# Output projection and MLP of a transformer block in split fp32r passes, with weights streamed in, and the loop over the lots written out

### What does this kernel compute?

```python
def _L1_cond_ref(x, timestep_embed, ...):     # DIM 256, H 16, DH 128, MLP 1024
    x1 = _ln(x) * (1.0 + scale1) + shift1
    qkv = (x1 @ qkv_w + qkv_b).reshape(Bc, Tc, 3, H, DH)
    ...
    attn_out = jnp.einsum('bhts,bshd->bthd', attn, v).reshape(Bc, Tc, INNER)
    attn_out = attn_out @ out_w + out_b
    x = x + gate1 * attn_out
    x2 = _ln(x) * (1.0 + scale2) + shift2
    h = jax.nn.gelu(x2 @ ffn_w1 + ffn_b1, approximate=False)
    x = x + gate2 * (h @ ffn_w2 + ffn_b2)
    return x
```

### What was edited?

The output projection and both MLP layers become split products of three fp32r passes, as q, k and v were. Their weights are split too (40 pieces in place of 24, now the high part by ScalarE and the low part by GpSimd, two pieces in each of the last 20 GRU steps) and are loaded again for each lot: the output weights of a quad into one buffer, each half of the MLP into a place of the ring. The activations need a low part as well: VectorE makes it for each head of the attention output and each of the 8 hidden tiles, and ScalarE takes GELU of a hidden tile twice (once rounded to fp32r, once in float32). The MLP goes in two halves of 4 hidden tiles, with the next lot's first steps between them. The loops over the lots are written out.

```diff
 # TensorE
+            def sum_split(ps, narrow, wide, first, final):
+                for k, (n, w) in enumerate(((0, 0), (1, 0), (0, 1))):
+                    last = mm(ps[:, :], narrow(n), wide(w), start=(first and k == 0), stop=(final and k == 2))
+                return last
             def project_out(s, q):
+                pe.wait_ge(out_in.sem, out_in.at(s, 16 * (q + 1)))
                 for h in range(QUAD):
                     ring1.wait_emptied(pe, s, "o", QUAD * q + h)
                     for c in range(C):
-                        last = mm(y_bank[c][:, :], w_out[:, QUAD * q + h, c * P:(c + 1) * P], oT[:, h, :],
-                                  start=(q == 0 and h == 0), stop=(q == QUADS - 1 and h == QUAD - 1))
+                        at = h % 2 * D + c * P
+                        last = sum_split(y_bank[c], lambda n: w_out[:, h // 2, n, at:at + P], lambda n: split[:, h, n, :],
+                                         q == 0 and h == 0, q == QUADS - 1 and h == QUAD - 1)
...
+            def second_layer(s, m):
+                pe.wait_ge(h_ready2.sem, h_ready2.at(s, m + 1))
+                for c in range(C):
+                    last = sum_split(y_bank[c], lambda n: f2_part(m, c, n), lambda w: split[:, m % HALF, w, :], m == 0, m == 2 * HALF - 1)
...
             def mlp(s, ahead):
+                pe.wait_ge(unit_in[0].sem, unit_in[0].at(s, 48))
+                banks = [begin(ring1, s, "h", m) for m in range(HALF)]
+                for c in range(C):
+                    pe.wait_ge(xm2_high_ready.sem, xm2_high_ready.at(s, c + 1))
+                    for m in range(HALF):
+                        for n in range(2):
+                            mm(banks[m][:, :], f1_part(m, c, n), xm2_high[:, c, :], start=(c == 0 and n == 0), stop=False)
...
+                for m in range(2):
+                    second_layer(s, m)
                 if ahead is not None:
                     lead_tokens(ahead)
+                for m in range(2, HALF):
+                    second_layer(s, m)
...
+                for m in range(HALF, 2 * HALF):
+                    ps = begin(ring1, s, "h", m)
                     for c in range(C):
+                        last = sum_split(ps, lambda n: f1_part(m, c, n), lambda w: (xm2_low if w else xm2_high)[:, c, :], c == 0, c == C - 1)
+                    last.then_inc(ring1.filled_sem, 1)
+                if ahead is not None:
+                    lead_features(ahead)
+                for m in range(HALF, 2 * HALF):
+                    second_layer(s, m)
 # ScalarE
+            def hidden(s, m):
+                if m >= HALF:
+                    act.wait_ge(f2_used.sem, f2_used.at(s, m - HALF + 1))
+                ps = ring1.wait_filled(act, s, "h", m)
+                act.activation(split[:, m % HALF, 0, :], ps[:, :], ACT.Gelu, bias=column("ffn_b1", m)).then_inc(h_high_ready.sem, 1)
+                act.activation(hT[:, m, :], ps[:, :], ACT.Gelu, bias=column("ffn_b1", m)).then_inc(ring1.emptied_sem["act"], 1)
 # VectorE
+            def lower_outputs(s, q, part):
+                for h in (QUAD * q + k for k in part):
+                    dve.wait_ge(o_high_ready.sem, o_high_ready.at(s, h + 1))
+                    dve.scalar_tensor_tensor(split[:, h % QUAD, 1, :], ring1.bank("o", h)[:, :], column("qkv_b", 2 * H + h),
+                                             split[:, h % QUAD, 0, :].bitcast(F32), ALU.add, ALU.subtract).then_inc(ring1.emptied_sem["dve"], 1)
+            def lower_hidden(s, m):
+                ring1.wait_emptied(dve, s, "h", m)
+                dve.tensor_tensor(split[:, m % HALF, 1, :], hT[:, m, :], split[:, m % HALF, 0, :].bitcast(F32), ALU.subtract).then_inc(h_ready2.sem, 1)
...
                         widen(r, q)
+                        lower_outputs(s, q, (0, 1))
                         shifted(ring_of(r), r, q, 1, prob2, two)
+                        lower_outputs(s, q, (2, 3))
 # SyncE, in each lot
+                ring1.wait_filled(sp, s, "s", 0)
+                unit(2)
+                sp.wait_ge(oT_used.sem, oT_used.at(s, 1))
+                unit_out(1)
+                unit(3)
+                sp.wait_ge(oT_used.sem, oT_used.at(s, 2))
+                unit_out(2)
+                unit_half(0)
...
+                    unit_out(0)
+                    sp.wait_ge(f2_used.sem, f2_used.at(s, HALF))
                     unit(0)
 # all engines
-            with pe.Fori(1, LOTS - 1) as s:
+            for s in range(1, LOTS - 1):
                 lot(s, s - 1, s + 1)
```

More of the change, by code:

```diff
@@ L47 @@
 UNIT = PARTS * C
-PIECES = QUADS * UNIT
+QKV_PIECES = QUADS * UNIT
+OUT_PIECES = H * D // PIECE
+HALF = 4
+HALF_PIECES = C + HALF * D // PIECE
+PIECES = QKV_PIECES + OUT_PIECES + 2 * HALF_PIECES
+SLOTS = 4
 DT, EPSILON, ALPHA, BETA, CLAMP = 0.01, 0.08, 0.7, 0.8, 20.0
@@ L129, in first_fills @@
             fills += qk(q + 1)
-        fills += [("o", QUAD * q + h, "act") for h in range(QUAD)]
+        fills += [("o", QUAD * q + h, "dve") for h in range(QUAD)]
         if q < QUADS - 1:
@@ L133, in first_fills @@
     fills += [("y", 0, "dve"), ("y", 1, "dve"), ("m2", 0, "dve"), ("m2", 1, "dve")]
-    fills += [("h", m, "act") for m in range(MLP // P)]
-    return fills + [("xin", 0, "act"), ("xin", 1, "act"), ("m1", 0, "dve"), ("m1", 1, "dve")]
+    fills += [("h", m, "act") for m in range(HALF)] + [("xin", 0, "act"), ("xin", 1, "act")]
+    return fills + [("h", m, "act") for m in range(HALF, 2 * HALF)] + [("m1", 0, "dve"), ("m1", 1, "dve")]
+LEAD_FILLS = 4 + HALF
 def second_fills():
@@ L240, in build @@
         xm_high, xm_low = sb("xm_high", [P, C, LOT], F32R), sb("xm_low", [P, C, LOT], F32R)
-        w_out = sb("w_out", [P, H, D])
-        w_f1 = sb("w_f1", [P, C, MLP])
-        w_f2 = sb("w_f2", [P, MLP // P, D])
+        xm2_high, xm2_low = sb("xm2_high", [P, C, LOT], F32R), sb("xm2_low", [P, C, LOT], F32R)
+        w_out = sb("w_out", [P, QUAD * D // PIECE, 2, PIECE], F32R)
+        split = sb("split", [P, SLOTS, 2, PIECE], F32R)
         w_qkv2 = sb("w_qkv2", [P, C, 3 * D])
@@ L360, in build @@
         fills1, fills2 = first_fills(), second_fills()
-        ring1 = Ring(fills1, bank[0:4], sem("filled1").sem, {w: sem(w + "_emptied1").sem for w in ("act", "dve")}, lead=4)
+        ring1 = Ring(fills1, bank[0:4], sem("filled1").sem, {w: sem(w + "_emptied1").sem for w in ("act", "dve")}, lead=LEAD_FILLS)
         ring2 = Ring(fills2, bank[6:8], sem("filled2").sem, {w: sem(w + "_emptied2").sem for w in ("act", "dve")})
@@ L399, in build, with split_at @@
         block = ctx.enter_context(nc.Block())
+        FIRST_SPLIT = T - PIECES // 2
+        def split_at(t):
+            return range(2 * (t - FIRST_SPLIT), 2 * (t - FIRST_SPLIT) + 2) if t >= FIRST_SPLIT else ()
         X_PAIRS = T // 2
@@ L457, in _ @@
[L457 to L467, removed]
-                    unit(0)
-                    unit(1)
@@ L470, in _ @@
[L470 to L482, removed]
+                    plain_part(q // 2, (q % 2 * PARTS + part) * C * PIECE, w_src[:, :, at_col:at_col + PIECE], PIECE)
@@ new lines, in piece_out, with pieces_sent @@
+            def piece_out(n):
+                sp.wait_ge(low_split.sem, n + 1)
+                sp.dma_start(w_parts[:, n, :, :], split[:, n % SLOTS, :, :].bitcast(F32)).then_inc(split_sent[n % SLOTS].sem, 16)
+            def pieces_sent(n):
+                for k in range(SLOTS):
+                    sp.wait_ge(split_sent[k].sem, 16 * len(range(k, n, SLOTS)))
+            def unit(q):
+                qk = 2 * C
+                sp.dma_start(w_ring[:, q % 2, 0:qk, :, :].bitcast(F32), w_parts[:, q * UNIT:q * UNIT + qk, :, :]).then_inc(unit_in[q % 2].sem, 16)
+                sp.dma_start(w_ring[:, q % 2, qk:UNIT, :, :].bitcast(F32), w_parts[:, q * UNIT + qk:(q + 1) * UNIT, :, :]).then_inc(unit_v_in[q % 2].sem, 16)
@@ new lines, in unit_half, with unit_out @@
+            def unit_half(half):
+                at = QKV_PIECES + OUT_PIECES + half * HALF_PIECES
+                sp.dma_start(w_ring[:, half, 0:HALF_PIECES, :, :].bitcast(F32), w_parts[:, at:at + HALF_PIECES, :, :]).then_inc(unit_in[half].sem, 16)
+            def unit_out(q):
+                n = OUT_PIECES // QUADS
+                at = QKV_PIECES + q * n
+                sp.dma_start(w_out[:, :, :, :].bitcast(F32), w_parts[:, at:at + n, :, :]).then_inc(out_in.sem, 16)
+            for n in range(2 * UNIT):
+                piece_out(n)
@@ new lines, in _ @@
+            plain_part(2, 0, A["L1_cond_out_w"].rearrange("(h p) n -> p h n", p=P), D)
+            plain_half(2, H * D, 0)
+            for n in range(2 * UNIT, QKV_PIECES):
+                piece_out(n)
+            plain_half(3, 0, 1)
+            pieces_sent(2 * UNIT)
+            for n in range(QKV_PIECES, PIECES):
+                piece_out(n)
+                k = n - QKV_PIECES
+                if k < 2 * UNIT:
```

(137 more changed lines are left out.)

78 lines of the change are left out of this document (39 added, 39 removed).

### Where does the old version spend its time?

One profiled execution on the slowest core, in us unless ns is written; L12 is line 12 of the kernel. 1 busy time (PEld: TensorE's weight loads), 2 busy tenths in 40 slices (PEclk: granted clock), 3 DMA queues, 4 the chain that ended last, 5 costly groups with the idle time before them and its releaser, 6 DMA issues.

```text
span 1977.5 us, 37629 instructions
## 1 busy us (share of the span) xinstructions
PE 1851.7 (94%) x14599; PEld 1387.3 (70%) x14599; DVE 1052.3 (53%) x2447; ACT 814.5 (41%) x1764; POOL 402.6 (20%) x333
## 2 busy tenths in 40 slices
PE   6999699899999999999998999999999996699998
PEld 6999676477567757765775677477657752499998
DVE  3445322453635545554536455445645454688887
ACT  2444343253334334333443343353334421167776
POOL 0265300040003004001400120040004003033333
PEclk9999899899999999999999999999999997699999
DMA  9225133022112301310311113013103000000000
GB/s 336 96 95 223 43 129 128 0 112 82 65 41 89 123 7 66 129 65 2 128 65 65 66 65 129 1 65 129 65 1 129 1 9 0 1 15 18 20 17 23
DMA packets 22575, 140.39 MB, mean 71 GB/s; under 512 B 1964, under 2 KB 9864, under 8 KB 17800
## 3 DMA queue, kind: packets, MB, share of 16 engines
q1 hardware_dynamic: 22408, 138.07, 17.9%
HBM read 120.90 MB, written 17.17 MB: 70 GB/s over the span
## 4 chain that ended last, share of the span: by engine, by line
issue 56%; PE 26%; POOL 12%; DVE 4%; DMA 1%; ACT 1%; SPq 0%; POOLq 0%; DVEq 0%; ACTq 0%
PE bank L731 7%; POOL rstd L553 7%; PE bank L680 4%; PE bank L670 4%; PE bank L782 3%; POOL arena L606 2%; PE bank L775 1%; PE bank L804 1%; POOL arena L593 1%; POOL arena L602 1%; PE bank L741 1%; DMA arena<-in_L_cond_ada_w 1%; POOL arena L573 1%; PE bank L842 1%; PE bank L821 1%
## 5 line engine op out<-in xcount | busy, mean ns | idle before, releaser
L1046 ACT ACTIVATE arena<-bank,col 128x512 f32<-128x512 f32 x448 | 307.4, 689 | 469.0 <-PE bank L731 311.9
L731 PE MATMUL bank<-xm_high,w_ring 128*128 128x512 f32 x1024 | 331.9, 399 | 4.0 <-DVE xm_low L1386 4.0
L553 POOL TENSOR_TENSOR rstd<-spread,minus_half 128x4 f32<-128x4 f32 x24 | 24.3, 1011 | 1111.9 <-DVE spread L1319 956.2
L782 PE MATMUL bank<-arena,w_out 128*128 128x512 f32 x512 | 228.3, 598 | 0.0
L731 PEld LDWEIGHTS bank<-xm_high,w_ring 128*128 128x128 f32 x1024 | 193.1, 189 | 47.0 <-DVE xm_low L1386 4.4
L731 PE MATMUL bank<-xm_low,w_ring 128*128 128x512 f32 x512 | 200.2, 391 | 0.0
L553 POOL TENSOR_TENSOR rstd<-ss,minus_half 128x32 f32<-128x32 f32 x32 | 172.8, 5427 | 109.8 <-DVE ss L1392 109.8
L1363 DVE STREAM_TRANSPOSE arena<-arena 32x512 f32<-32x512 f32 x256 | 179.9, 703 | 8.5
L782 PEld LDWEIGHTS bank<-arena,w_out 128*128 128x128 f32 x512 | 94.6, 190 | 114.5 <-issue 111.5
L731 PE MATMUL bank<-w_ring,xm_high 128*128 128x512 f32 x512 | 161.4, 396 | 0.0
L1046 ACT ACTIVATE arena<-bank 128x512 f32<-128x512 f32 x176 | 104.2, 596 | 125.2 <-PE bank L731 78.4
(11 more groups left out here) (142 smaller groups left out, 2940.5 us busy)
## 6 DMA issues: line engine op xcount, KB each, us to landing
w_ring<-w_parts SPq DMA_DIRECT2D x32, 3072.0 KB, 10.8
w_parts<-arena SPq DMA_DIRECT2D x24, 512.0 KB, 2.6
arena<-in_L_cond_qkv_w SPq DMA_DIRECT2D x12, 512.0 KB, 11.1
arena<-in_x SPq DMA_DIRECT2D x4, 1024.0 KB, 8.4
out_x<-arena SPq DMA_DIRECT2D x32, 128.0 KB, 1.7
w_out<-in_L_cond_out_w SPq DMA_DIRECT2D x1, 2048.0 KB, 17.9
w_f<-in_L_cond_ffn_w SPq DMA_DIRECT2D x2, 1024.0 KB, 15.3
arena<-in_L_cond_ada_w SPq DMA_DIRECT2D x1, 1536.0 KB, 14.6
```

The source lines that it names most:

```text
L553: pool.tensor_tensor(dst, src, minus_half[:, 0:n], ALU.pow).then_inc(dst_ready.sem, 1)
L731: last = mm(ps[:, :], narrow(c, n), wide(c, w), start=((c, n, w) == (0, 0, 0)), stop=((c, n, w) == last_pass))
L782: last = mm(y_bank[c][:, :], w_out[:, QUAD * q + h, c * P:(c + 1) * P], oT[:, h, :], start=(q == 0 and h == 0), stop=(q == QUADS - 1 and h ...
L1046: act.activation(dst, ps[:, 0:width], func, **kw).then_inc(ring.emptied_sem["act"], 1)
```

### What were the times without the change?

| | before |
|---|---|
| time, median of 3 runs | 1978.26 us (1977.17 to 1979.83) |
| the profiled execution: time, span | 1979.28 us, 1977.5 us |
| busy: PE, PEld, DVE | 1851.7, 1387.3, 1052.3 us |
| busy: ACT, POOL | 814.5, 402.6 us |
| 600 to 1560 us (960 us): PE, DVE, ACT busy | 934.31, 496.00, 366.43 us |
| granted TensorE clock there, of full speed | 0.99 |
| DMA there | 70 GB/s, 18% busy |

### What was predicted before the run?

TensorE was taken to bound the lots, busy 934 of 960 us. From 1978 us, less 92 for shorter products, plus 48 for waits, came 1934 us; written-out addressing made it 1928 us, range 1888 to 1964.

### Faster or slower?

Change in run time: -2.9%.

| | before | after |
|---|---|---|
| time, median of 4 runs | 1977.74 us (1977.17 to 1979.83) | 1920.35 us (1919.18 to 1924.63) |
| ratio, 95% interval | | 0.9712 [0.9695, 0.9729] |
| the profiled execution: time, span | 1979.28 us, 1977.5 us | 1924.63 us, 1922.9 us |
| busy: PE, DVE, ACT | 1851.7, 1052.3, 814.5 us | 1778.7, 1195.4, 851.7 us |
| span less busy PE | 125.8 us | 144.2 us |

The change made the kernel 2.9% faster. TensorE lost 73.0 us of busy time, but the span only 54.6 us: TensorE now stands still 18.4 us longer. The profiled execution after is the slowest of its four (mean clock 0.962); the other three took 1919.18 to 1920.81 us at 0.966 to 0.967. The page of the kernel after shows the new products of the output projection as 768 instructions, and the subtraction that VectorE had not done before (the last row).

What follows compares the result with a forecast made beforehand.

Steps and rivals of the forecast that it cites:

- written-out addressing: Short chains of the lots: addressing written out may add a little gain, taking the forecast from 1934 to 1928 us.
- Gain of a product: Output projection and MLP: each split product saves 0.18 us of TensorE, 64 a lot, 92 us over 8 lots.
- What comes back: Waits on VectorE and ScalarE in each lot: 7.5 us at most, counted as 6 us a lot, 48 us.
- The middle quads: Second attention: two subtractions of about 0.7 us behind shifted scores, 0.63 us covered; 0.8 us for each of three quads.
- After the last quad: Gate after the last projection: VectorE's queue holds it, the 1.5 us won there are lost, with 0.4 us more.
- The head of the MLP: First second-layer product waits for the modulated input's low part, two GELUs of 0.69 us and a subtraction: about 3.4 us.
- Weight loads in time: Streamed weights grow from 12 to 20 MB a lot, but DMA is 18% busy and each load has several us of lead.
- the way to a slower time: Late weight loads, about 14 us a lot in four or five places: about 2000 us; chance of slower 0.09.
- The loop written out gives little: Loops over the lots: writing them out gains little, since TensorE hardly waits at a lot's start.

### Why the prediction held, and where its sum was off

The main cause of the outcome is the time that a product takes of TensorE: 0.70 us in three fp32r passes against 0.87 us in float32. With one float32 product put back in place of the three passes, and all else of the change kept, the kernel took 1982.8 us, against 1920.35 us changed and 1976.5 us before in the same comparison. About half of the gain reaches the time only because the loops over the lots were written out too: with them put back it took 1947.1 us. The prediction said 1928 us; the measured 1920.35 us lies in its range of 1888 to 1964 us.

That it came within 8 us is in part luck. Measured on the profiled executions it put the gain 5 us too high and the waits 30 us too high, had nothing for the 14 us lost at the lower clock, and took off 6 us for written-out addressing, of which the kernel before showed 2; these errors cancel but for 5 us.

- *Gain of a product: right.* It said 0.18 us saved on each of 512 products, 92 us. The trace after shows 0.17 us, so 512 x 0.17 = 87 us.
- *What comes back: right in kind, too large in size, and one part missing.* It added 48 us for waits on VectorE (its single waits add up to 7.7 us a lot and not to the 7.5 that it named; it then counted 6). TensorE's idle time grew by 18.4 us, from 125.8 to 144.2 us. What the prediction didn't see is a loss in busy time: that fell by 73.0 us, 14 us short of 87, with the mean granted clock down from 0.971 to 0.962. With VectorE's subtraction for the attention output cut to one column the clock came back to 0.971 and the busy time to 1763.9 us, 87.8 us under that of before. So 87 - 14 - 18 = 55 us, which is the profiled span's 54.6.
- *The middle quads: mis-sized.* It said 0.8 us of new waiting in each of the three quads before the last, as two subtractions stand in VectorE's queue; in a middle lot the wait rose by 0.25 us, from 0.21 to 0.46 us. The two subtractions fill VectorE's 0.70 us of waiting for the exponential, so the sum behind it starts 0.5 us later (1.24 us after the shifted scores at a lot's end, where it was 0.70), and in the middle of a lot TensorE sees half of that.
- *After the last quad: right.* It said that VectorE's queue would hold what follows and that the 1.5 us won there would be lost; TensorE ended the projection 1.4 us sooner and waited 1.68 us for VectorE's transposes. With VectorE's subtractions for the attention output cut to one column the time fell by 14 us, to 1906.6 us: in the profiled executions 4.2 us less idle time and 14.8 us less busy time, at a mean clock of 0.971 against 0.962.
- *The head of the MLP: right in kind, mis-sized.* It said 3.4 us of waiting for two GELUs and a subtraction; 1.38 us were waited, since the low part of the input was there in time and the low passes of the other hidden tiles still ran while ScalarE worked on the first. With the second GELU and the subtraction of the hidden tiles cut to one column the kernel took 1911.4 us, 9 us less.
- *Weight loads in time: right.* TensorE waited for a load of the projection's weights once, 0.2 us, and for no other streamed weights, so the way to a slower time did not come about.
- *"The loop written out gives little": the step that failed.* Its reason, that TensorE hardly waits at a lot's start, was read from the kernel before, and there it holds: with the loops alone written out that kernel took 1975.4 us, ratio 0.9991 [0.9981, 1.0]. In the changed kernel the loops put back cost 27 us (1947.1 us), and 20 of them came back when TensorE alone had its loop written out (1927.5 us). TensorE's branch back takes 3.5 us in both kernels; before, it was hidden behind 16 float32 instructions that had been issued, 6.9 us of work, and with the loops kept in the changed kernel the last six passes wait for VectorE and end 1.7 us after their release, so 2.1 to 2.5 us of it lie open at each of five returns, 11.7 us in all. The time came out below the forecast all the same, since the change itself wrote the loops out. The split passes with the loops kept are worth 29 us, the loops alone 2 us, both together 57 us.

### What carries over to other kernels?

A change that shortens the busiest engine's work uncovers what was hidden behind that work: read, for each thing that seems free (a branch, a neighbour's queue), how long the work is that hides it, and whether that gets shorter or waits later. Price the helper work of a cheaper form at the place where it stands in the other engine's queue, since two subtractions of 0.7 us cost 0.25 us in one place and 1.7 us in another. And look at the granted clock beside the waits: here, in the profiled execution, nearly half of what was given back was no idle time but the same matmuls at the lower clock.

### What did the runs show of the hardware that was not expected?

- A branch back to the start of a loop over a whole lot took TensorE's sequencer, which issues its instructions, 3.5 us (3.51 us median before, 3.45 us in the changed kernel with its loops put back), while the one that falls through took 83 ns. The Trainium skill, Runtime: NRT & Kernel Launch, section Instruction fetch mechanics, says that a taken branch whose target lies outside the pages held forces a fetch of the target before execution goes on; the long taken branch and the short one at the end agree with that, and no run here measured the fetch itself. In the same trace of the kernel before, the branch of the GRU's loop took 0.21 us (median); a pass of that loop holds 200 of TensorE's matmuls and weight loads, one of the lots' loop about 2,890. The kernel before shows that work issued ahead of the branch can hide it all: TensorE's next lot there follows without a gap.
- The granted clock stayed at the lower level for 10.2 us in four of the six middle lots of the changed kernel, where it was 3.4 us in most lots before, though only one wait of 1.6 to 1.7 us had been added ahead of it; in one middle lot the fall came some 5 us before the transposes of the normalised tokens, after that wait, where before it came in the 2.48 us of waiting for them. With VectorE's subtraction for the attention output cut to one column it was 3.4 us again in five of the six. With the hidden tiles' second GELU and subtraction cut instead, that wait stayed and the low stretches still shortened, to 34 us in the six lots from 51, so the wait alone does not set them. The 14 us of busy time lost is that of the profiled execution, at a mean clock of 0.962; at the 0.966 to 0.967 of the other three the loss is some microseconds smaller (an estimate: their spans are 4 to 5 us shorter).
